# Attention scores of a three-layer kernel: fp32 on four row groups in place of three bf16 parts, and rotary pair exchange by a matmul

## The chip, the cores and the metric

One core of a Trainium2 chip runs the whole program. The metric is device time in microseconds for one execution. TensorE is called PE, VectorE DVE, ScalarE ACT, GpSimd POOL and the engine that issues the transfers SP.

## What is computed

The input is 16 sequences of 512 tokens and 256 features in fp32. A mixture-of-experts layer (64 experts, top 6, and a shared feed-forward), an attention layer and a second mixture-of-experts layer follow each other, each behind a layer norm and added to its input. The change is in the attention:

```python
q = (x @ wq).reshape(B, T, H, D)          # B 16, T 512, H 16, D 16
lat = x @ w_down
k = (lat @ wk_up).reshape(B, T, H, D)
v = (lat @ wv_up).reshape(B, T, H, D)
q = _apply_rope(q, cos, sin); k = _apply_rope(k, cos, sin)
scores = jnp.einsum('bqhd,bkhd->bhqk', q, k) * scale
pages = jnp.arange(T) // PAGE_SIZE        # 64
allowed = pages[None, :] <= pages[:, None]
scores = jnp.where(allowed[None, None], scores, jnp.finfo(scores.dtype).min)
attn = jax.nn.softmax(scores, axis=-1)
out = jnp.einsum('bhqk,bkhd->bqhd', attn, v).reshape(B, T, E)
return out @ wo
```

## The kernel before

The program runs five stages in turn: route and shared feed-forward, experts, attention, and the first two again. Attention (function `attention`, from L914) takes one sequence, called a batch, at a time. It is a software pipeline over three batches: in the turn of batch b it computes the probabilities and outputs of b, the row maxima of b + 1, and the projections and rotation of b + 2.

All engines walk the same list of steps (`TURNS`, L828). Twelve of its turns are the same list `FULL_TURN`, made by `place`, which spreads the main steps by shares and puts the others at fractions written by hand (`PROJECT`, `VALUES`, `TAIL`, `MAXIMA`). Each engine runs its part of every step in that order and skips what is not its own.

The scores are computed twice. A step `S1` (pass of maxima, L1346) computes scores with queries on the rows of one PSUM bank of 128 x 512 fp32, and DVE reduces them to the row maxima (L1259, L1254). A step `S2` (pass of probabilities, L1358) computes the transposed scores with the negated maxima added as further rows of the contraction; ACT takes the exponential from the bank into `a_probs` (L1161). Only allowed tiles are computed. For a quad of four heads, group A is four banks (512 columns each), group B four banks (pieces of 384 and 128 columns) and group C two banks (two pieces of 256), thus 10 banks a quad and 40 a pass. `PV` (L1374) multiplies the probabilities of a group by the values: four heads at a time on the four groups of 32 columns of PE, each 128 rows deep, in fp32. `OUT`, `AT` and `WO` transpose, normalise and project the result.

Score banks and the banks of all other steps but PV come from one ring of six PSUM banks (`p_ring`, in the trace a_p_ring). Before PE writes a bank, it waits until its reader, six uses ago, is done.

The scores of before are bf16 matmuls. Query and key are each split into three bf16 parts, high, middle and low: `HIGH` (ACT cast L1206, POOL subtraction L1123), `SPLIT` (ACT cast L1210, POOL subtraction L1130). SP then writes 2 x 6 copies of parts for each half of the heads (`STACK`) into `p_qs` and `p_ks`, so that a head's 16 features fill 96 rows and one contraction of 100 or 103 rows sums the six products. The negated maxima go through three parts too (`NEG`, five small POOL instructions from L1091; `MAX`, four bf16 transposes on PE at L1412, an ACT copy L1198 and three transfers).

For rotation, ACT copies a projection from PSUM to `a_qk` (L1177). `SWAP` then exchanges pairs of rows by a shuffle on DVE (L1270, behind a one-element copy L1269 that carries the wait), and POOL multiplies by sine and cosine and adds (L1113, L1114, L1116).

Of the kernel before, what the change touches and what calls it, by code (L numbers as in the profile page):

```python
# [5 lines left out]
BF16 = mybir.dt.bfloat16  # L6
# [6 lines left out]
P = 128  # L13
# [513 lines left out]
def experts(nc, w, dram, accs, tag, to, pre=None):  # L527

    with ExitStack() as ctx:
# [169 lines left out]
GROUPS = "ABC"
GROUP_BANKS = {"A": 4, "B": 4, "C": 2}


def score_pieces(group, n):

    if group == "A":
        return [(n, 3, 0, 512)]
    if group == "B":
        return [(n, 2, 0, 384), (n, 0, 384, 128)]  # L710
    return [(2 * n, 1, 0, 256), (2 * n + 1, 1, 256, 256)]


def banks_of(kind, quad, group):
    return [(kind, quad, group, k) for k in range(GROUP_BANKS[group])]


def quads_maxima(quads):
    return [s for g in quads for x in GROUPS for s in banks_of("S1", g, x)]

# [14 lines left out]
ALL_MAXIMA = quads_maxima(range(QUADS))  # L735
MAXIMA = ([((n + 0.5) / len(ALL_MAXIMA), step) for n, step in enumerate(ALL_MAXIMA)]
          + [(0.58, ("NEG", 0)), (0.75, ("MAX", 0))])
LATE_MAXIMA = [(0.02, ("NEG", 1)), (0.15, ("MAX", 1))]


def quads_probs(first, last):

    steps = []
    for g in range(first, last):
        steps += banks_of("S2", g, "A")
        if g > first:
            steps += [("PV", g - 1, "C")]
        steps += banks_of("S2", g, "B") + [("PV", g, "A")]
        if g > first:
            steps += [("OUT", g - 1)]  # L750
        steps += banks_of("S2", g, "C") + [("PV", g, "B")]
    return steps + [("PV", last - 1, "C")]


OUTPUTS = quads_probs(0, QUADS)
SHARE = {"S1": 6, "S2": 6, "PV": 4, "OUT": 2, "NEG": 0, "MAX": 1}

# [14 lines left out]
def with_stacks(steps):  # L772

    out = list(steps)
    for half in range(2):
        at = max(out.index(("S2", 2 * half + 1, "C", GROUP_BANKS["C"] - 1)), out.index(("SPLIT", K_TILES[half])))
        out.insert(at + 1, ("STACK", half))
    return out


ENTERING = PROJECT + NEXT_INPUT
FULL_TURN = with_stacks(place(OUTPUTS, VALUES + TAIL + ENTERING + MAXIMA + LATE_MAXIMA))


# [8 lines left out]
def from_to(first, last, steps):  # L793
# [4 lines left out]
FIRST_INPUT = of_batch(-2, [("XT", 0), ("XT", 1), ("Q", 0), ("LAT", 0), ("SWAP", 0), ("K", 0), ("SWAP", 1),  # L798
                            ("Q", 1), ("K", 1), ("SWAP", 2), ("HIGH", 0), ("HIGH", 1), ("SPLIT", 0), ("SPLIT", 1),
                            ("STACK", 0), ("SWAP", 3), ("SUM",), ("STATS", 0), ("STATS", 1), ("STATS", 2), ("STATS", 3),  # L800
                            ("NORM",)])
FIRST_SCORES = steps_of(
    from_to(0.0, 0.36, of_batch(-1, quads_maxima(range(2))))
    + from_to(0.36, 0.72, of_batch(-1, quads_maxima(range(2, QUADS))))
    + from_to(0.58, 1.0, of_batch(0, quads_probs(0, 2)))
    + at_places(-2, [(0.032, ("HIGH", 2)), (0.052, ("HIGH", 3)), (0.082, ("SPLIT", 2)), (0.112, ("SPLIT", 3)),
                     (0.113, ("STACK", 1))])
    + at_places(0, [(0.74, ("NEG", 1)), (0.82, ("MAX", 1))])
    + at_places(-1, [(0.01, ("V", 0)), (0.03, ("V", 1)), (0.05, ("XT", 0)), (0.08, ("XT", 1)), (0.11, ("LAT", 0)),
                     (0.15, ("Q", 0)), (0.365, ("NEG", 0)), (0.37, ("SWAP", 0)), (0.20, ("K", 0)), (0.38, ("SWAP", 1)),  # L810
                     (0.42, ("HIGH", 0)), (0.33, ("Q", 1)), (0.39, ("K", 1)), (0.40, ("MAX", 0)), (0.46, ("HIGH", 1)),
                     (0.49, ("SPLIT", 0)), (0.53, ("SPLIT", 1)), (0.54, ("SWAP", 2)), (0.56, ("STACK", 0)),
                     (0.62, ("SWAP", 3)), (0.68, ("HIGH", 2)), (0.78, ("SUM",)), (0.80, ("HIGH", 3)),
# [799 lines left out]
```

## Time and profile before

| what | value |
|---|---|
| median of 3 runs | 2078.44 us (2070.83 to 2088.26) |
| the profiled execution | 2082.85 us, its span 2081.1 us |
| granted PE clock, mean of the span | 0.951 of full |
| busy: PE, DVE, ACT, POOL | 86%, 60%, 51%, 42% |
| attention, from its first instruction to its last output matmuls | 573 to 1420 us of the span |

A busy PE is an engine with at least one matmul in flight. A matmul's record runs on after its last column went in, so what one costs in a stream is the distance between two starts. A line of the trace names output <- inputs, then the shape.

### The profile page before, as it was taken

The page shows a single profiled execution, that of the slowest core. Times are in us where ns is not written, and L with a number is a line of the kernel's source. Part 1 is how long each engine was busy: PE and PEld are TensorE (multiplying, and loading weights), DVE is VectorE, ACT ScalarE, POOL GpSimd, SP SyncE. Part 2 cuts the span into 40 slices and gives each one's busy share as a digit, 9 for nine tenths or more (in the row PEclk, how much of TensorE's full clock was granted, in tenths as well). Part 3 has the DMA queues.
Part 4 walks back from the last instruction along what each step waited for, and adds up shares of the span by engine and source line. Part 5 has one row for each costly group of instructions (what it writes and reads, how often), then busy time and mean ns, then how long its engine had stood idle before and what let it go on. Part 6 is the DMA issues. An engine that isn't in the chain of part 4 may idle for free. (4 is left out here: it accounts for less than half of the span.)

```text
span 2081.1 us, 33794 instructions
## 1 busy us (share of the span) xinstructions
PE 1787.1 (86%) x11330; PEld 1141.7 (55%) x11330; DVE 1253.2 (60%) x3079; ACT 1071.1 (51%) x2132; POOL 871.6 (42%) x938
## 2 busy tenths in 40 slices
PE   5999997999737899999999999996999999866773
PEld 3656655888622344445545444553556656755672
DVE  4878885443345677777777777761878877322221
ACT  4766763111024577777777777773667765100000
POOL 1101101688736566666666665500101100555553
PEclk9999998999967899999999999997999999999986
DMA  2443533999734333434444444312233431777763
GB/s 82 129 129 128 161 130 107 254 260 260 154 102 122 112 113 114 113 113 113 121 125 130 131 119 113 95 41 83 79 92 105 130 114 53 202 189 183 179 164 40
DMA packets 218233, 269.71 MB, mean 130 GB/s; under 512 B 18378, under 2 KB 185322, under 8 KB 218094
## 3 DMA queue, kind: packets, MB, share of 16 engines
q1 hardware_dynamic: 193518, 230.20, 36.6%
q0 software_dynamic: 24576, 37.77, 9.8%
q8 instruction: 74, 1.21, 0.3%
q14 instruction: 65, 0.53, 0.1%
HBM read 136.17 MB, written 80.25 MB: 104 GB/s over the span
## 5 line engine op out<-in xcount | busy, mean ns | idle before, releaser
L1259 DVE TENSOR_REDUCE a_smax<-a_p_ring 128x1 f32<-128x512 f32 (+2 forms) x768 | 353.8, 505 | 153.6 <-PE a_p_ring L1346 148.5
L1161 ACT ACTIVATE a_probs<-a_p_ring 128x512 f32<-128x512 f32 x640 | 363.8, 606 | 104.1 <-PE a_p_ring L1358 102.4
L1346 PE MATMUL a_p_ring<-p_ks,p_qs 100*128 100x512 bf16 (+3 forms) x1024 | 247.4, 306 | 45.9 <-ACT a_probs L1161 20.6
L611 ACT ACTIVATE e_silu<-e_p_up 88x256 f32<-88x256 f32 x128 | 48.6, 380 | 458.7 <-PE e_p_up L653 360.8
L653 PE MATMUL e_p_up<-e_xT,h_w 128*88 128x128 f32 x2048 | 259.1, 282 | 0.0
L47 POOL TENSOR_TENSOR f_rstd<-f_mv,eps 128x4 f32<-128x4 f32 x32 | 25.6, 799 | 554.2 <-DVE f_mv L41 549.6
L1358 PE MATMUL a_p_ring<-p_qs,p_ks 103*128 103x512 bf16 (+3 forms) x1024 | 244.2, 305 | 7.0 <-ACT a_probs L1161 6.7
L653 PEld LDWEIGHTS e_p_up<-e_xT,h_w 128*88 128x88 f32 x2048 | 243.3, 164 | 0.2
L455 PE MATMUL f_p_up<-f_xnT,f_ws1T 128*128 128x512 f32 x384 | 187.7, 612 | 1.5 <-ACT f_xnT L250 1.5
L575 POOL DMA_INDIRECT e_got<-rows,slot_token x128 | 126.5, 988 | 145.0 <-issue 135.3
L625 DVE TENSOR_TENSOR e_hidden<-e_silu,e_p_up 88x256 f32<-88x256 f32 x128 | 53.4, 417 | 221.5 <-ACT e_silu L611 165.3
L496 PE MATMUL f_p_z<-f_ws2T,f_hidden 128*128 128x256 f32 (+1 forms) x768 | 184.1, 390 | 1.7 <-DVE f_hidden L343 1.7
L1374 PE MATMUL a_p_out<-a_probs,p_v 128*32 128x512 f32 (+3 forms) x2048 | 176.8, 445 | 6.3 <-ACT a_probs L1161 6.3
L455 PE MATMUL f_p_up<-f_xnT,f_ws3T 128*128 128x512 f32 x384 | 181.4, 595 | 0.0
L1346 PEld LDWEIGHTS a_p_ring<-p_ks,p_qs 100*128 100x128 bf16 x1024 | 88.2, 99 | 154.6 <-issue 57.7
L496 PEld LDWEIGHTS f_p_z<-f_ws2T,f_hidden 128*128 128x128 f32 (+1 forms) x768 | 146.4, 194 | 34.8 <-issue 14.2
L581 POOL DMA_INDIRECT out<-e_y,slot_token x64 | 101.5, 1586 | 121.3 <-DMA out<-e_y,slot_token 118.0
L1358 PEld LDWEIGHTS a_p_ring<-p_qs,p_ks 103*128 103x128 bf16 x1024 | 85.9, 98 | 112.6 <-issue 50.1
L1113 POOL TENSOR_TENSOR a_swapped<-a_swapped,p_sin 128x512 f32<-128x512 f32 x62 | 79.1, 1276 | 152.6 <-DVE a_swapped L1270 152.5
L645 PE MATMUL e_p_turn<-ident,e_got 128*128 128x128 f32 x256 | 55.3, 299 | 98.4 <-DMA e_got<-rows,slot_token 97.6
L660 PE MATMUL e_p_y<-h_w,e_hidden 88*128 88x256 f32 x512 | 136.3, 389 | 0.1
L455 PEld LDWEIGHTS f_p_up<-f_xnT,f_ws3T 128*128 128x128 f32 x384 | 73.7, 192 | 93.5 <-issue 93.5
(142 smaller groups left out, 3243.4 us busy)
## 6 DMA issues: line engine op xcount, KB each, us to landing
h_w<-w_in SPq DMA_DIRECT2D x128, 352.0 KB
p_qs<-a_parts SPq DMA_DIRECT2D x192, 128.0 KB, 2.5
p_ks<-a_parts SPq DMA_DIRECT2D x192, 128.0 KB, 2.5
h_w<-w_in SPq DMA_DIRECT2D x128, 176.0 KB
rows<-f_row SPq DMA_DIRECT2D x32, 640.0 KB, 6.9
h_x<-x_in SPq DMA_DIRECT2D x16, 512.0 KB, 5.9
acc<-h_x SPq DMA_DIRECT2D x16, 512.0 KB, 2.8
acc<-blank SPq DMA_DIRECT2D x16, 512.0 KB, 4.0
```

The source lines that it names most:

```text
L455: ins = nc.tensor.matmul(p_up[n][g][0:m, :], ws[:, h, j * P:j * P + m], xnT[:, h, :], start=(h == 0), stop=(h == DC - 1))
L496: ins = nc.tensor.matmul(p_z[:, s, :], hidden[j][0:m, t * P:(t + 1) * P], ws2T[0:m, j, :], start=(j == 0), stop=(j == 2))
L575: nc.gpsimd.indirect_dma_start(out=got[s][:], out_offset=None, in_=dram.rows, in_offset=bass.IndirectOffsetOnAxis(ap=w.slot_token[:, e:e + ...
L581: nc.gpsimd.indirect_dma_start(out=accs[e % len(accs)], out_offset=bass.IndirectOffsetOnAxis(ap=w.slot_token[:, e:e + 1].bitcast(U32), axi ...
L653: ins = nc.tensor.matmul(p_up[s % 2][0:IH, g, :], w13[s][:, h, g * IH:(g + 1) * IH], xT[s % 2][:, h, :], start=(h == 0), stop=(h == DC - 1))
L660: ins = nc.tensor.matmul(p_y[s % 2][:], hidden[s % 2][:, g, :], w2[s][:, g, :], start=(g == 0), stop=(g == 1))
L1113: nc.gpsimd.tensor_tensor(swapped[r % 2][:], swapped[r % 2][:], sin[:], ALU.mult)
L1161: nc.scalar.activation(to[:], p_score[s][:], ACT.Exp, scale=SCALE).then_inc(score_free[s], 1)
L1259: ins = nc.vector.tensor_reduce(smax[:, t, 4 * g + h:4 * g + h + 1], p_score[s][:, at:at + length], AX.X, ALU.max)
L1346: ins = nc.tensor.matmul(p_score[s][:, at:at + length], qs[1 - u][0:SR + MASK, 4 * g + h, t * P:(t + 1) * P], ks[1 - u][0:SR + MASK, 4 * g ...
L1358: ins = nc.tensor.matmul(p_score[s][:, at:at + length], ks[u][0:SR + MASK + TOP, 4 * g + h, t * P:(t + 1) * P], qs[u][0:SR + MASK + TOP, 4 ...
L1374: ins = nc.tensor.matmul(p_out[g % OUT_BANKS][h * HP:(h + 1) * HP, t * P:T], v[u][:, t, 4 * g + h, :], probs[k][:, at:at + length], start= ...
```

## The change

Scores become fp32 matmuls with a contraction of 20 (maxima) or 21 (probabilities) rows: 16 features, 4 rows of mask and, for probabilities, one row for the maxima. Four heads of a quad lie at rows 0, 32, 64 and 96 of `p_qs` and `p_ks`, one in each of PE's four groups of 32 rows. A step `SS` is a burst: two banks of the maxima pass (heads 0, 1) and two of the probabilities pass (heads 2, 3), then a second burst with the heads exchanged. PE waits for all four banks before the first matmul of a burst. Group C now holds a head's tiles of two quads, so that all bursts are four banks. There are 20 bursts of 4 banks in a full turn, as there were 80 banks before.

Gone are `HIGH`, `SPLIT` and `NEG`; `STACK` is four transfers of fp32 rows per tile (16 a batch, 24 before), and `p_qs` and `p_ks` have three buffers instead of two. The maxima are transposed by fp32 matmuls with 8 columns of output rows (`MAX`), and one transfer carries them instead of three. `SWAP` is an fp32 matmul of `a_qk` with a permutation (`p_pairs`) into a ring bank, and an ACT copy from it to `a_swapped`; DVE's shuffle is gone. The ring stays at six banks, and `a_probs` grows from 10 to 12.

```diff
-    return [(2 * n, 1, 0, 256), (2 * n + 1, 1, 256, 256)]
+    return [(0, 1, 0, 256), (1, 1, 256, 256)]
...
+ORDER = [("A", 0), ("C", 0), ("B", 0), ("A", 1), ("B", 1)]
+def bursts(maxima, probs, group, second):
+    if probs is None:
+        return [("SS", maxima + (group, second, (0, 1, 2, 3)), None)]
+    if maxima is None:
+        return [("SS", None, (probs, group, second, (0, 1, 2, 3)))]
+    return [("SS", maxima + (group, second, (0, 1)), (probs, group, second, (2, 3))),
+            ("SS", maxima + (group, second, (2, 3)), (probs, group, second, (0, 1)))]
...
-    pre.qs = [sb(f"qs{u}", [P, H, T], BF16) for u in range(2)]
+    pre.qs = [sb(f"qs{u}", [P, QUADS, T]) for u in range(BUFFERS)]
...
+                    for h in range(GROUP):
+                        sp.dma_start(to[group_rows(h, 0, HD), 2 * e:2 * e + 2, :],
+                                     qk[r][group_rows(h, 0, HP), :]).then_inc(stack_loaded[e], 16)
...
+                            for _, s, used, _, _, _, _, _ in tiles:
+                                wait_count(pe, score_free[s], used)
+                            for q, block, at, length in score_pieces(group):
+                                for h, s, used, which, queries, keys, rows, quad in tiles:
+                                    of = group_rows(h, 0, rows)
+                                    if which == "maxima":
+                                        ins = nc.tensor.matmul(p_score[s][:, at:at + length],
+                                                               queries[of, quad + q, block * P:(block + 1) * P],
+                                                               keys[of, quad + q, 0:length], start=True, stop=True)
+                                    else:
+                                        t = NT - 1 - block
+                                        ins = nc.tensor.matmul(p_score[s][:, at:at + length],
+                                                               keys[of, quad + q, t * P:(t + 1) * P],
+                                                               queries[of, quad + q, t * P:T], start=True, stop=True)
+                                    if at + length == T:
+                                        ins.then_inc(score_ready[s], 1)
...
-                                ins = nc.tensor.transpose(p_misc[m][:, t * P // 2:(t + 1) * P // 2].bitcast(BF16),
-                                                          smax_parts[e][:, t, :], ident16[:])
+                                ins = nc.tensor.matmul(p_misc[m][0:H // 2, t * P:(t + 1) * P],
+                                                       smax[:, t, e * H // 2:(e + 1) * H // 2], w.ident[:],
+                                                       start=True, stop=True)
...
+                        elif kind == "SWAP":
+                            r = step[1]
+                            m = take_misc()
+                            wait_read(("Q" if r in Q_TILES else "K", r // 2))
+                            ins = nc.tensor.matmul(p_misc[m][:], pre.pairs[:], qk[r][:], start=True, stop=True)
+                            ins.then_inc(misc_ready[m], 1)
```

On PE, in the second half of a full turn, this stood in the program of before for group B of a quad (L1358 probabilities, L1346 maxima; the number behind a_p_ring is the bank):

```order
L1358 MATMUL a_p_ring1<-p_qs0,p_ks0 128x384
L1358 MATMUL a_p_ring1<-p_qs0,p_ks0 128x128
L1346 MATMUL a_p_ring2<-p_ks1,p_qs1 128x384
L1346 MATMUL a_p_ring2<-p_ks1,p_qs1 128x128
L1358 MATMUL a_p_ring3<-p_qs0,p_ks0 128x384
L1358 MATMUL a_p_ring3<-p_qs0,p_ks0 128x128
L1346 MATMUL a_p_ring4<-p_ks1,p_qs1 128x384
L1346 MATMUL a_p_ring4<-p_ks1,p_qs1 128x128
```

The same place of the changed program, two bursts one behind the other (L1255 maxima, L1260 probabilities):

```order
L1255 MATMUL a_p_ring1<-p_ks2,p_qs2 128x384
L1255 MATMUL a_p_ring3<-p_ks2,p_qs2 128x384
L1260 MATMUL a_p_ring2<-p_qs1,p_ks1 128x384
L1260 MATMUL a_p_ring4<-p_qs1,p_ks1 128x384
L1255 MATMUL a_p_ring1<-p_ks2,p_qs2 128x128
L1255 MATMUL a_p_ring3<-p_ks2,p_qs2 128x128
L1260 MATMUL a_p_ring2<-p_qs1,p_ks1 128x128
L1260 MATMUL a_p_ring4<-p_qs1,p_ks1 128x128
L1255 MATMUL a_p_ring5<-p_ks2,p_qs2 128x384
L1255 MATMUL a_p_ring1<-p_ks2,p_qs2 128x384
L1260 MATMUL a_p_ring0<-p_qs1,p_ks1 128x384
L1260 MATMUL a_p_ring2<-p_qs1,p_ks1 128x384
```

Before, a bank is asked for as each pair of pieces comes up, and is the one used six steps ago. Now the second burst asks at once for banks 5, 1, 0 and 2, of which 1 and 2 were written by the burst just ahead of it.

In the first half of a turn PE now has, between and behind the two bursts of group B of the first quad, the pair exchange (L1346 of the changed kernel; L1296 is AT):

```order
L1260 MATMUL a_p_ring3<-p_qs1,p_ks1 128x128
L1260 MATMUL a_p_ring5<-p_qs1,p_ks1 128x128
L1346 MATMUL a_p_ring0<-a_qk0,p_pairs 128x512
L1255 MATMUL a_p_ring1<-p_ks2,p_qs2 128x384
L1255 MATMUL a_p_ring3<-p_ks2,p_qs2 128x384
...
L1260 MATMUL a_p_ring4<-p_qs1,p_ks1 128x128
L1346 MATMUL a_p_ring5<-a_qk1,p_pairs 128x512
L1296 MATMUL a_p_ring0<-ident,a_attn 128x128 x4
```

Before, the exchange stood on DVE, between reductions, and took no bank:

```order
L1259 TENSOR_REDUCE a_smax<-a_p_ring2 128x1 x2
L1269 COPY a_wait_here<-p_ident16 128x1
L1270 STREAM_SHUFFLE a_swapped0<-a_qk0 128x512
L1259 TENSOR_REDUCE a_smax<-a_p_ring5 128x1 x2
```

So four fp32 matmuls of 512 columns a batch moved onto PE and four copies onto ACT, and each takes one of the six ring banks.

## Rows read from the trace of the kernel before

**Rows 1.** The page, busy time, share and instructions of each engine.

```profile
PE 1787.1 (86%) x11330; PEld 1141.7 (55%) x11330; DVE 1253.2 (60%) x3079; ACT 1071.1 (51%) x2132; POOL 871.6 (42%) x938
```

**Rows 2.** Timeline of ACT, one instruction in two turns: start us, us, engine, line.

```profile
725.76 0.59 ACT L1181 COPY a_latT<-a_p_ring 128x512 f32<-128x512 f32 x1 [0.85 <-PE a_p_ring L1428]
...
1309.68 0.59 ACT L1181 COPY a_latT<-a_p_ring 128x512 f32<-128x512 f32 x1 [0.85 <-PE a_p_ring L1428]
```

**Rows 3.** One stretch: us, then busy PE, PEld, DVE, ACT, POOL, clock, DMA.

```profile
860.00:909.00 49.00, 46.57 (x344) 24.23 (x336) 35.03 (x86) 36.05 (x72) 30.54 (x36) 1.00 0.42 120
```

**Rows 4.** Timeline of PE in the attention, 901 to 910 us.

```profile
901.00 1.07 PE L1374 MATMUL a_p_out<-a_probs,p_v 128*32 128x384 f32 x16
902.00 0.39 PE L1358 MATMUL a_p_ring<-p_qs,p_ks 103*128 103x512 bf16 x1
...
902.70 0.38 PE L1412 MATMUL a_p_ring<-p_ident,p_smax_parts 128*128 128x128 bf16 x4
902.92 0.38 PE L1358 MATMUL a_p_ring<-p_qs,p_ks 103*128 103x512 bf16 x1
903.14 0.38 PE L1346 MATMUL a_p_ring<-p_ks,p_qs 100*128 100x512 bf16 x1
...
905.17 0.64 PE L1374 MATMUL a_p_out<-a_probs,p_v 128*32 128x256 f32 x8
905.74 0.39 PE L1358 MATMUL a_p_ring<-p_qs,p_ks 103*128 103x384 bf16 x2
...
908.09 1.06 PE L1374 MATMUL a_p_out<-a_probs,p_v 128*32 128x512 f32 x8
909.09 0.39 PE L1346 MATMUL a_p_ring<-p_ks,p_qs 100*128 100x384 bf16 x2
909.32 0.61 PE L1385 MATMUL a_p_ring<-ident,a_outT 128*128 128x128 f32 x4
909.76 0.38 PE L1358 MATMUL a_p_ring<-p_qs,p_ks 103*128 103x256 bf16 x2
```

**Rows 5.** Timeline of PE: fp32 matmuls of 512, 128 and 256 columns.

```profile
151.70 1.88 PE L455 MATMUL f_p_up<-f_xnT,f_ws1T 128*128 128x512 f32 x4
153.42 1.88 PE L455 MATMUL f_p_up<-f_xnT,f_ws3T 128*128 128x512 f32 x4
...
451.96 1.26 PE L653 MATMUL e_p_up<-e_xT,h_w 128*88 128x128 f32 x10
...
1326.92 1.94 PE L1403 MATMUL a_p_ring<-p_wo,a_attnT 128*128 128x256 f32 x8
```

**Rows 6.** PV's own work in stretches of 0.08 us: us, then PE, PEld, ACT.

```profile
908.08:908.16 0.08, 0.07 (x4) 0.07 (x8) 0.00 (x0) 1.00 0.00 0
...
908.56:908.64 0.08, 0.08 (x8) 0.00 (x0) 0.00 (x0) 1.00 0.00 0
```

**Rows 7.** Timeline of PE's weight loads: four fp32 loads of 128 columns.

```profile
167.34 0.32 PEld L464 LDWEIGHTS f_p_gate<-ident,f_logitsT 64*128 64x128 f32 x4 [0.33 <-issue]
```

**Rows 8.** DVE and ACT in 800 to 1200 us by form: busy us, mean ns.

```profile
L1259 DVE TENSOR_REDUCE a_smax<-a_p_ring 128x1 f32<-128x512 f32 x134 | 89.4, 683 | 33.6 <-PE a_p_ring L1346 33.2
...
L1270 DVE STREAM_SHUFFLE a_swapped<-a_qk 128x512 f32<-128x512 f32 x32 | 23.6, 739 | 0.3 <-issue 0.3
...
L1161 ACT ACTIVATE a_probs<-a_p_ring 128x512 f32<-128x512 f32 x332 | 190.5, 604 | 52.8 <-PE a_p_ring L1358 52.0
...
L1206 ACT CAST a_parts<-a_qk 128x512 bf16<-128x512 f32 x34 | 21.2, 623 | 0.2 <-POOL a_qk L1116 0.2
...
L1177 ACT COPY a_qk<-a_p_ring 128x512 f32<-128x512 f32 x32 | 19.0, 594 | 15.8 <-PE a_p_ring L1428 13.2 <-PE a_p_ring L1435 2.6
```

**Rows 9.** Timeline of DVE: the two reductions of a bank of group B.

```profile
909.52 0.76 DVE L1259 TENSOR_REDUCE a_smax<-a_p_ring 128x1 f32<-128x384 f32 x2 [1.11 <-PE a_p_ring L1346]
```

**Rows 10.** The page, POOL's first subtraction.

```profile
L1123 POOL TENSOR_TENSOR a_qk<-a_qk,a_parts 128x512 f32<-128x512 f32 x62 | 71.1, 1159 | 15.3 <-ACT a_parts L1206 15.3
```

**Rows 11.** Timeline of PE: the first scores of the attention.

```profile
609.27 0.61 PE L1346 MATMUL a_p_ring<-p_ks,p_qs 100*128 100x512 bf16 x1 [11.11 <-DMA p_ks<-a_parts]
```

More of the change, by code:

```diff
@@ new lines, in passes @@
+def passes(maxima, probs, entering=False):
+    steps = []
+    for group, second in ORDER:
+        steps += bursts(maxima, probs, group, second)
+        if probs is None:
+            continue
+        if (group, second) == ("A", 0) and entering:
+            steps += [("PV", probs - 1, "B", 1)]
+        elif (group, second) == ("C", 0):
+            steps += [("PV", probs, "A", 0)] + [("OUT", 2 * probs - 1)] * entering
+        elif (group, second) == ("B", 0):
+            steps += [("PV", probs, "C", 0)]
+        elif (group, second) == ("A", 1):
+            steps += [("PV", probs, "B", 0)]
+        elif (group, second) == ("B", 1):
+            steps += [("PV", probs, "A", 1), ("PV", probs, "C", 1), ("OUT", 2 * probs)]
+    return steps
@@ L734 @@
 TAIL = [(0.11, ("OUT", QUADS - 1)), (0.25, ("AT", 0)), (0.30, ("AT", 1)), (0.44, ("WO", 0)), (0.53, ("WO", 1))]
[L735 to L756, printed above, removed]
+MAXIMA = [(0.56, ("MAX", 0))]
+LATE_MAXIMA = [(0.08, ("MAX", 1))]
+SHARE = {"SS": 4, "PV": 1, "OUT": 1}
 def steps_of(placed):
@@ L769, in place @@
     return steps_of(spread + list(placed))
[L772 to L782, printed above, removed]
 def of_batch(b, steps):
@@ L818, in with_stack @@
-def with_stack(half, steps):
-    out = list(steps)
-    at = max(out.index(("S2", 2 * half + 1, "C", GROUP_BANKS["C"] - 1)), out.index(("SPLIT", K_TILES[half])))
-    return out[:at + 1] + [("STACK", half)] + out[at + 1:]
-SECOND_SCORES = place(quads_probs(2, QUADS), VALUES + ENTERING + MAXIMA + [(0.06, ("OUT", 1))])
-SECOND_SCORES = with_stack(1, SECOND_SCORES)
-SECOND_SCORES.insert(SECOND_SCORES.index(("SPLIT", K_TILES[0])) + 1, ("STACK", 0))
+    from_to(0.0, 0.34, of_batch(0, passes((0, 0), None)))
@@ L828 @@
+SECOND_SCORES = place(passes((1, 0), None) + passes((1, 1), 1) + [("PV", 1, "B", 1)],
+                      VALUES + ENTERING + [(-0.01, ("MAX", 1)), (0.45, ("MAX", 0))])
 TURNS = ([(b, [step]) for b, step in FIRST_INPUT + FIRST_SCORES]
@@ L875, in open_attention, with group_rows @@
     return pre
-def load_mask(sp, dram, pre):
-    sp.dma_start(pre.mask32, dram.mask).then_inc(pre.mask_loaded, 16)
+def group_rows(h, first, last):
+    return slice(HP * h + first, HP * h + last)
 def load_attention(sp, w, dram, pre):
@@ L966, in attention, with maxima, take_banks, probs_at @@
         result_stored = [sem(f"result_stored{n}") for n in range(2)]
-        def maxima(step, b, u):
-            return (0, b + 1, 1 - u) if step[1] == 0 else (1, b, u)
+        def maxima(step, b):
+            return (0, b + 1) if step[1] == 0 else (1, b)
         def batch_of(step, b):
             return b - 1 if step == TAIL[0][1] else b
+        def take_banks(step, scores):
+            of_maxima, of_probs = [], []
+            for n in range(GROUP):
+                if step[2] is None or (step[1] is not None and n % 2 == 0):
+                    of_maxima.append(scores.next())
+                else:
+                    of_probs.append(scores.next())
+            return (list(zip(step[1][-1], of_maxima)) if step[1] else [],
+                    list(zip(step[2][-1], of_probs)) if step[2] else [])
+        def probs_at(group):
+            return {"A": 0, "B": GROUP, "C": 2 * GROUP}[group]
         def turns(eng, turn):
@@ L1218, in _ @@
             def _(dve):
-                swap_pairs = [i ^ 8 for i in range(32)]
                 def statistics(n, t):
```

413 lines of the change are left out of this document (154 added, 259 removed).

## The prediction

> **What bounds the kernel now.** I read the busy line of the page first. PE is at 86% of the span and DVE, ACT and POOL are at 60, 51 and 42% [rows 1]. The change touches only the attention, so I next looked for its period. One instruction that runs once a turn starts at 725.76 us and, 12 turns later, at 1309.68 us [rows 2]: 48.7 us a turn. In a stretch of 49 us inside it PE is busy for 46.6 us at clock 1.00 (2.4 GHz), DVE for 35.0, ACT for 36.1 and POOL for 30.5 [rows 3]. PE sets the turn, and the 2.4 us in which nothing is in flight are the visible waits.
>
> A busy share says little about what PE could still take, so I build its stream from distances between starts. One bf16 bank of 512 columns takes 0.22 us (902.92 to 903.14), and so do the pieces of a smaller bank [rows 4]. PV takes 1.00 us for group A (908.09 to 909.09), 1.00 for B (901.00 to 902.00) and 0.57 for C (905.17 to 905.74) [rows 4]. Four transposes take 0.44 us and the four bf16 transposes of the maxima 0.22 us [rows 4]. An fp32 matmul is two instructions, each of 512 columns 0.43 us (151.70 to 153.42 for four); for 256 columns (1.94 - 0.38) / 7 = 0.22 us, the 0.38 being the record of one; for 128 columns (1.26 - 0.28) / 9 = 0.11 us [rows 5].
>
> A turn holds 80 score banks, 17.6 us; four quads of PV, 10.3; 8 transposed banks (OUT, AT, XT), 3.5; 16 fp32 instructions of 512 columns (Q, K, latent), 6.9; 24 of 256 (V, WO), 5.3; two MAX steps, 0.4. The sum is 44.0 us. The turn takes 48.7, so 4.7 us are slack: 2.4 visible waits and 2.3 in changes between kinds of matmul.
>
> **Scores, 80 banks to 20 bursts.** No row shows row groups. The nearest is PV, which runs four heads on four column groups in fp32: four matmuls are in flight in its first 0.08 us and the second instructions join half-way [rows 6]. Eight instructions of 512 columns thus take 1.00 us, where one column group alone would need 8 x 0.43 = 3.4 us, and four at once 2 x 0.43 = 0.86. The 0.14 us more is the change of kind. A burst is the same eight instructions, so I take 1.0 us for it. From below it costs 0.86. From above, if the groups overlapped in pairs only, 1.7, and not at all, 3.4. Groups B and C have two pieces a burst, and each wants 8 weight loads of 128 columns. Four such loads take 0.32 us with 0.14 for the last record, so 0.06 us each [rows 7], 0.48 us for eight, which is more than the 0.21 us of a 128-column piece and about that of 256 columns (0.43). If loads don't overlap across groups, B's burst costs 0.64 + 0.48 = 1.1. I stay at 1.0: 20 x 1.0 = 20.0 us against 17.6, so **+2.4**, from -0.5 (20 x 0.86) to +5 at 1.13 a burst.
>
> The trace gives PV a gain of 3.4 / 1.00 over one group. The Trainium skill ("TensorE: Matmul & The Clock Gate", Measured speedup vs the span model) has 3.07 for four row groups of 512 columns. By that page a burst would be 3.4 / 3.07 = 1.1 us and a turn 2.2 us longer than mine, some 30 us in all; no run so far shows row groups.
>
> **Pair exchange.** Four fp32 matmuls of 512 columns on PE are 8 x 0.43 = **+3.4 us** a turn. Nothing hides this while PE sets the turn. **Maxima:** 8 fp32 instructions of 128 columns a step are 0.87 us for 0.22, twice a turn **+1.3**.
>
> **Relief of the others.** DVE loses 4 shuffles of 0.74 us [rows 8]. ACT loses 8 casts of 0.62 and gains 4 copies of 0.59 [rows 8], -2.6 us. POOL loses 8 large subtractions at about 1.16 us [rows 10], 9.3 us. STACK issues 16 transfers where it issued 24. I cost all these at nothing: the three engines have 13 us or more free in a turn [rows 3], and what hides them is PE. They would count only if PE's stream fell below theirs.
>
> PE's stream becomes 44.0 + 2.4 + 3.4 + 1.3 = **51.1 us**.
>
> **The added wait.** This is the step I rest most on. PE waits for four banks at once, out of six. As the order rows of the change show, a second burst directly behind the first wants the banks of the first one's first maxima tile and first probabilities tile. So it starts only when DVE and ACT have read one tile each. The four matmuls of a burst end together; then comes the tail of the record, 0.38 - 0.21 = 0.17 us, a reduction of 0.68 us [rows 8] (0.76 for a bank of B [rows 9]) and about 0.1 us of signalling, an estimate: 0.95 us, 1.03 for B. ACT's exponential, 0.60 [rows 8], hides beside it. The 0.14 us of change of kind in my burst falls away there, so 0.8 and 0.9 are added. Queued behind the waiting burst on PE is everything, PV and projections too.
>
> In a full turn, the second half has five such bare pairs: 3 x 0.8 + 2 x 0.9 = 4.2 us. In the first half other steps stand between: those with a projection of 1.7 us cover the wait, a pair exchange of 0.86 us does not, since it takes a bank itself and so asks for the third tile (a second maximum: 0.17 + 2 x 0.76 + 0.1 = 1.8 us, 0.9 uncovered), which happens twice, and V and XT leave 0.4: 2.2 us. Behind bursts followed only by a short PV (0.57) or by OUT some 0.7 more come. Sum 7.1 us, where the visible waits were 2.4: **+4.7**, from +1 (the signal is quicker and tiles end one after another) to +7.
>
> A turn is then 48.7 + 7.1 + 4.7 = 60.5 us, +11.8. Fourteen turns carry both passes with all or nearly all of the input steps: +165 us. Attention's start gets shorter: PE waits 11.1 us for the first stacked keys [rows 11], behind casts and subtractions which vanish. One chain of two casts (0.62) and two subtractions (1.16) is 3.6 us, and the two tiles of the first half follow one another: I take -10 us, from 0 to -20. The other four stages have the same instructions, so nothing.
>
> The profiled execution took 2082.85 us, 1.75 over its span and 4.4 over the median of 2078.44. Against the median: 2078.4 + 165 - 10 = 2233 us. I forecast 2233.
>
> The Trainium skill ("TensorEngine Tiling (Array Packing)", Key Properties) says that a change of tiling mode drains TensorE. Here the trace agrees: PV's 0.14 us. By that page every burst beside another kind pays, which the 1.0 us of a burst already holds.
>
> **Rivals.**
>
> *Work only, waits covered.* The ring wait hides, as DVE and ACT have time to spare. For it: both are under 75% busy in a turn. Against it: each bare pair has nothing of PE's between, whatever the load. The turn is then 48.7 + 7.1 + 0 to 1 = 56 us, +7.1 to 8: 2078 + 105 - 10 = 2173. With the cheapest burst, +4.2 + 0.5: about 2130. Together 22%.
>
> *Row groups overlap worse.* Bursts at 1.3 to 1.7 us, because loads or banks of different groups get in each other's way. For it: 128-column loads, four times as wide as PV's. Against: PV's eight loads start within 0.16 us [rows 6]. At 1.7 us a burst 14 us a turn more: 2430. At 1.3, 2315. 15% together. That they don't run side by side at all (3.4 us, +48 us a turn, near 2900) is the case where the change doesn't do what it says: 2%.
>
> *Faster.* The 4.7 us of slack is caused by the fine alternation of passes and by ACT's casts, POOL's chain and their in-order waits, and it goes. A turn is then PE's bare stream, with bursts at 0.86: 44.0 - 0.5 + 3.4 + 1.3 = 48.2 us, -0.5 each, and with 20 us from the start 2078 - 7 - 20 = 2051. It decides from a turn under 48.7 + 10 / 14 = 49.4 us on. For it: POOL and ACT lose most. Against: PE's visible waits are only 2.4 us a turn. 5%.
>
> **Chances and range.** My case holds 53%, with its own range 2195 to 2275; covered waits 22%; worse overlap 17%; faster 5%; within 1% (about what a measurement of this kernel can tell from no change) 3%, a mixture of cheapest burst, covered waits and a shorter start. The range 2125 to 2330 leaves out the faster case, no change, the two-by-two and serial cases. Chances: faster by over 1% 0.05, within 1% 0.03, slower 0.92.
>
> **What would show it.** Right: the period of a turn near 60 us; bursts of scores at about 1.0 us from start to start of the next kind; PE idle before L1255 after DVE's reductions for 5 us or more a turn; DVE and ACT less busy a turn than 35 and 36 us of 49; four matmuls in flight in a burst. Wrong: a turn under 52 us; bursts with one or two in flight; a bare pair whose second burst starts under 0.3 us after the first one's last column; ACT above 90% in the turn, which would make it the bound in PE's place.

## The result and the profile after

The changed kernel takes 2359.62 us (median of 4, 2350.42 to 2361.91), the kernel before 2078.61. The ratio is 1.1341, with a 95% interval of 1.1284 to 1.1398. The change costs about 280 us, and the interval is far from 1. The forecast was 2233 us in a range of 2125 to 2330, so slower was right and the size was not.

The page, busy time of each engine of the changed kernel, answers to [rows 1]:

```profile
PE 2010.9 (85%) x13634; PEld 1231.6 (52%) x13634; DVE 1205.2 (51%) x2881; ACT 1056.5 (45%) x2068; POOL 690.8 (29%) x654
```

The engines beside PE are relieved as expected, and PE has as large a share of a longer span. The starts of one instruction twelve turns apart give the turn, as in [rows 2] (timeline of ACT: start, us, engine):

```profile
743.05 0.59 ACT L1101 COPY a_latT<-a_p_ring 128x512 f32<-128x512 f32 x1 [0.76 <-PE a_p_ring L1332]
...
1548.28 0.59 ACT L1101 COPY a_latT<-a_p_ring 128x512 f32<-128x512 f32 x1 [0.76 <-PE a_p_ring L1332]
```

A turn is 67.1 us, where it was 48.7 before and 60.5 was forecast. The same twelve turns as one stretch, first of the kernel before and then of the changed one (us, busy PE, PEld, DVE, ACT, POOL, granted clock, DMA share, GB/s):

```profile
725.76:1309.68 583.92, 553.54 (x4034) 290.75 (x4033) 420.64 (x1032) 432.48 (x852) 364.12 (x420) 1.00 0.42 120
```

```profile
743.05:1548.28 805.23, 726.40 (x5762) 358.08 (x5761) 390.77 (x888) 423.08 (x805) 226.30 (x204) 0.92 0.19 55
```

Three things are read here. Time without a matmul in flight is span minus PE: 30.4 us before, 78.8 after, so 2.5 and 6.6 us a turn. The clock was 1.00 in all of the turns and is now 0.92 on average. And PE's busy time itself grew by (726.4 - 553.5) / 12 = 14.4 us a turn, of which part is only the slower clock.

The granted clock in these traces is at one of two levels, 2.4 GHz (1.00) or 1.2 GHz (0.50). In stretches of 2 us of one turn the fall is seen:

```profile
986.00:988.00 2.00, 1.01 (x21) 0.67 (x20) 1.74 (x5) 1.08 (x2) 0.00 (x0) 1.00 0.02 4
988.00:990.00 2.00, 1.73 (x28) 0.67 (x20) 1.42 (x4) 1.09 (x2) 0.00 (x0) 1.00 0.00 0
990.00:992.00 2.00, 1.19 (x12) 0.34 (x8) 1.62 (x3) 1.09 (x2) 0.00 (x0) 1.00 0.00 0
992.00:994.00 2.00, 2.00 (x20) 0.59 (x16) 1.59 (x6) 1.08 (x2) 1.31 (x3) 0.52 0.00 0
994.00:996.00 2.00, 2.00 (x24) 1.22 (x16) 0.00 (x0) 1.68 (x4) 0.27 (x2) 0.50 0.00 0
```

This is the second half of a turn, where burst follows burst with only PV and OUT between. What PE did there, on its timeline (L1255 maxima, L1260 probabilities, L1276 PV):

```profile
985.08 0.59 PE L1255 MATMUL a_p_ring<-p_ks,p_qs 20*128 20x384 f32 x2
...
987.21 0.59 PE L1255 MATMUL a_p_ring<-p_ks,p_qs 20*128 20x384 f32 x2 [0.99 <-DVE a_smax L1169]
...
989.20 0.70 PE L1255 MATMUL a_p_ring<-p_ks,p_qs 20*128 20x512 f32 x2 [0.27 <-DVE a_smax L1169]
...
991.16 0.70 PE L1255 MATMUL a_p_ring<-p_ks,p_qs 20*128 20x512 f32 x2 [0.81 <-DVE a_smax L1169]
```

The bracket is the forecast ring wait: the second burst of a bare pair (987.21 and 991.16 us) starts 0.8 to 1.0 us after anything was in flight, released by DVE's reduction.

One wait a turn is of another kind. The last bare pair of the turn is released by ACT, after 1.2 to 2.8 us, 19.1 us in the twelve turns. Here are ACT and PE in the next turn (L58 is the layer norm of a later input, the step `NORM`; L1075 the exponential):

```profile
1060.59 2.07 ACT L58 ACTIVATE a_x<-a_x,a_shift,a_rstd 128x256 f32<-128x256 f32 x4 [0.55 <-POOL a_shift L52]
1062.57 1.06 ACT L1075 ACTIVATE a_probs<-a_p_ring 128x512 f32<-128x512 f32 x2
```

```profile
1063.29 0.59 PE L1255 MATMUL a_p_ring<-p_ks,p_qs 20*128 20x384 f32 x2 [2.82 <-ACT a_probs L1075]
```

`NORM` stands in ACT's order ahead of the exponentials that free the ring, so PE waits for both. No run here moves `NORM`.

The prices of single steps, on the same view in the first half at full clock (L1352 is V, L1315 MAX, L1346 the pair exchange, L1296 AT):

```profile
1003.85 0.70 PE L1255 MATMUL a_p_ring<-p_ks,p_qs 20*128 20x512 f32 x2
...
1004.38 0.59 PE L1255 MATMUL a_p_ring<-p_ks,p_qs 20*128 20x512 f32 x2
...
1004.92 1.13 PE L1352 MATMUL a_p_ring<-p_wv,a_latT 128*128 128x256 f32 x4
...
1009.10 1.04 PE L1315 MATMUL a_p_ring<-ident,a_smax 128*8 128x128 f32 x8
1010.07 0.48 PE L1255 MATMUL a_p_ring<-p_ks,p_qs 20*128 20x256 f32 x2
...
1022.34 1.12 PE L1346 MATMUL a_p_ring<-a_qk,p_pairs 128*128 128x512 f32 x2
1023.30 0.60 PE L1296 MATMUL a_p_ring<-ident,a_attn 128*128 128x128 f32 x4
```

A burst takes 1.07 us (1003.85 to 1004.92), a MAX 0.97 and an exchange 0.96. Against before, a turn's stream grows by 20 x 1.07 - 17.6 = 3.8 us for scores, 4 x 0.96 = 3.8 for exchanges and 2 x (0.97 - 0.22) = 1.5 for the maxima: 9.1. Idle time adds 6.6 - 2.5 = 4.0. The clock adds 0.08 x 67.1 = 5.4, good to 0.3 us, as the clock is given to two digits. The sum is 18.5 us, and the turn grew by 18.4; that it closes so well is closer than its terms are known.

### The profile page after: what moved, and what is told of

It is laid out like the page before. It is cut to its first block and busy times, and to the rows that moved or that the text cites. A ratio compares the mean times of both kernels' runs of the same rounds, so it can differ in the third digit from the quotient of the medians.

```text
span 2359.7 us, 38087 instructions
## 1 busy us (share of the span) xinstructions
PE 2010.9 (85%) x13634; PEld 1231.6 (52%) x13634; DVE 1205.2 (51%) x2881; ACT 1056.5 (45%) x2068; POOL 690.8 (29%) x654
## 5 line engine op out<-in xcount | busy, mean ns | idle before, releaser
L1169 DVE TENSOR_REDUCE a_smax<-a_p_ring 128x1 f32<-128x512 f32 (+2 forms) x768 | 345.1, 506 | 344.4 <-PE a_p_ring L1255 320.2
L1075 ACT ACTIVATE a_probs<-a_p_ring 128x512 f32<-128x512 f32 x640 | 346.1, 595 | 315.9 <-PE a_p_ring L1260 315.9
L1255 PE MATMUL a_p_ring<-p_ks,p_qs 20*128 20x512 f32 (+3 forms) x2048 | 386.5, 498 | 110.1 <-DVE a_smax L1169 70.7
L1260 PE MATMUL a_p_ring<-p_qs,p_ks 21*128 21x384 f32 (+3 forms) x2048 | 385.6, 498 | 3.0 <-ACT a_probs L1075 2.8
L1255 PEld LDWEIGHTS a_p_ring<-p_ks,p_qs 20*128 20x128 f32 x2048 | 187.8, 200 | 273.8 <-issue 247.8
L652 PE MATMUL e_p_up<-e_xT,h_w 128*88 128x128 f32 x2048 | 267.1, 288 | 1.5 <-DMA h_w<-w_in 1.5
L610 ACT ACTIVATE e_silu<-e_p_up 88x256 f32<-88x256 f32 x128 | 48.7, 380 | 468.9 <-PE e_p_up L652 384.4
L652 PEld LDWEIGHTS e_p_up<-e_xT,h_w 128*88 128x88 f32 x2048 | 251.0, 168 | 1.9 <-DVE e_xT L620 1.7
L1276 PE MATMUL a_p_out<-a_probs,p_v 128*32 128x512 f32 (+3 forms) x2048 | 205.7, 511 | 0.2 <-ACT a_probs L1075 0.2
L1260 PEld LDWEIGHTS a_p_ring<-p_qs,p_ks 21*128 21x128 f32 x2048 | 178.7, 199 | 7.3 <-issue 6.5
L1276 PEld LDWEIGHTS a_p_out<-a_probs,p_v 128*32 128x32 f32 x2048 | 60.8, 120 | 122.5 <-issue 96.2
```

What stands on the lines that cost most here:

```text
L652: ins = nc.tensor.matmul(p_up[s % 2][0:IH, g, :], w13[s][:, h, g * IH:(g + 1) * IH], xT[s % 2][:, h, :], start=(h == 0), stop=(h == DC - 1))
L1075: nc.scalar.activation(probs[probs_at(step[2][1]) + h][:], p_score[s][:], ACT.Exp, scale=SCALE).then_inc(score_free[s], 1)
L1169: ins = nc.vector.tensor_reduce(smax[:, t, at_head:at_head + 1], p_score[s][:, at:at + length], AX.X, ALU.max)
L1255: ins = nc.tensor.matmul(p_score[s][:, at:at + length], queries[of, quad + q, block * P:(block + 1) * P], keys[of, quad + q, 0:length], st ...
L1260: ins = nc.tensor.matmul(p_score[s][:, at:at + length], keys[of, quad + q, t * P:(t + 1) * P], queries[of, quad + q, t * P:T], start=True, ...
L1276: ins = nc.tensor.matmul(p_out[g % OUT_BANKS][h * HP:(h + 1) * HP, t * P:T], v[b % 2][:, t, GROUP * g + h, :], probs[probs_at(group) + h][ ...
```

## The experiments

Two theories stood after the result. **Theory 1**: the clock falls behind gaps, and the gaps come from the wait for four banks. **Theory 2**: the clock falls because matmuls of 20 rows leave much of PE's array without work, whatever the gaps. (A full burst has four of them side by side, 82 of the 128 rows, where a score matmul of before had 100 or 103.) All measured values are against the kernel before, on the same chip. The experiments ran on different chips, so their medians are compared by the ratios. The stretch rows stand together behind the last experiment.

**e1_dve_swap.** The changed kernel, with the pair exchange given back to DVE.

```diff
+                            nc.vector.tensor_copy(wait_here[:], w.ones[:, 0:1])
+                            nc.vector.stream_shuffle(swapped[r % 2][:], qk[r][:], swap_pairs).then_inc(pairs_ready, 1)
...
-                            ins = nc.tensor.matmul(p_misc[m][:], pre.pairs[:], qk[r][:], start=True, stop=True)
```

> The changed kernel with the pair exchange back on VectorE (shuffle, as before the change), all else as changed. In the changed kernel a turn is 67.1 us, of which I read 61 us at full clock and about 6 us from stretches at half clock. Theory 1 (stream plus ring waits plus a clock that falls behind gaps): 3.8 us of TensorE work and two 0.5 us waits go from each turn, all in its first half, where the clock is full, so 62 to 63 us a turn and 14 x 4.5 = 60 us less: about 2300. Theory 2 (the exchange is the cause of most of the loss, through the ring banks that it takes): over 10 us a turn, below 2220. Rival 3: more gaps without the exchange let the clock fall in the first half too, then above 2340.

2337.6 us, ratio 1.1226 (1.1182 to 1.1270), 64.6 us a turn. Only 2.5 of the 3.8 us came back: idle time rose from 6.6 to 8.1 us a turn, which fits exchanges having covered a part of the ring waits, and the clock stayed low (0.91). It is between Theory 1's number and rival 3's. The exchange isn't the main cause.

**e2_before_pe_swap.** The kernel before, with that one part of the change.

```diff
-                            nc.vector.stream_shuffle(swapped[r % 2][:], qk[r][:], swap_pairs).then_inc(pairs_ready, 1)
...
+                            ins = nc.tensor.matmul(p_misc[m][:], pre.pairs[:], qk[r][:], start=True, stop=True)
```

> The kernel before with one part of the change alone: the pair exchange as an fp32 matmul with a permutation and an ACT copy from a ring bank, DVE's shuffle gone. Theory 1 (TensorE's stream sets the turn there too): +3.8 us of matmuls a turn, 48.7 to 52.5, 15 to 16 turns: 2078 + 58 = about 2136. Rival: the slack of 4.7 us a turn takes half of it: 2105. Rival with the clock: gaps don't grow, so it stays at 1.00 in the turns.

2123.7 us, ratio 1.0187 (1.0158 to 1.0216), 51.7 us a turn at clock 1.00. The part costs 3.0 us a turn: 3.8 of stream, of which idle time (2.5 to 1.7) gave back 0.8. The 36 us by which it is slower than the kernel before lie between Theory 1's 58 and the 27 of the rival, in which slack takes half. That it is slower at all with less idle time shows again that PE's stream sets the turn.

**e3_pv_between.** Each PV moved between the bursts of a pair.

```diff
-        steps += bursts(maxima, probs, group, second)
+        pair = bursts(maxima, probs, group, second)
+        steps += pair[:1]
...
+        steps += pair[1:]
```

> The changed kernel with each PV (and the OUT behind it) moved between the two bursts of a pair. No instruction is added or removed. Theory 1 (bare pairs cost a ring wait of 0.8 to 1.0 us each, and the clock falls behind the gaps that they make): the waits shrink from 6.3 us a turn to about 3, the clock stays at 1.00 or nearly, a turn is 67.1 - 3 - 5 = 59 us: about 2250. Theory 2 (the low clock comes from matmuls of only 20 rows, whatever the gaps): the clock stays at 0.91 in the turn, only 3 us a turn go: about 2315. Rival: the waits only move behind the bursts: no change, 2355.

2354.9 us, ratio 1.1287 (1.1227 to 1.1348): no difference from the change that can be told. Idle time is 6.3 us a turn. The waits moved to where one group's last burst now meets the next group's first, as the rival said. This points to the number of fillers in the second half as what counts, and not the side on which they stand.

**e4_fill.** Work added: one deep matmul ahead of each second burst of the second half.

```diff
+                            if of_maxima and of_probs and step[1][1] == 1 and step[1][4] == (2, 3):
+                                s, used = tiles[0][1], tiles[0][2]
+                                wait_count(pe, score_free[s], used)
+                                nc.tensor.matmul(p_score[s][:], wk[:, 0:P], pre.cos[:], start=True, stop=True)
```

> The changed kernel with one extra fp32 matmul of 128 rows and 512 columns (0.86 us) ahead of the second burst of each pair in the second half of the turn, into a bank which the burst overwrites: five a turn, work put where TensorE waits. Theory 1 (the clock falls behind gaps): the gaps are filled, the clock stays at 1.00, 6 us come back and 0 to 1.5 are lost: about 2290, faster by adding work. Theory 2 (the clock falls for the shallow matmuls): clock about as now, time 2360 to 2385. Rival: the fill costs its full 4.3 us a turn: 2420.

2326.3 us, ratio 1.1146 (1.1115 to 1.1176), below the change's 1.1341 without touching intervals. It has 4.3 us a turn of useless work more and is 2.2 us a turn faster. Idle time fell to 3.1 us and the clock rose to 0.98. The time is neither Theory 1's 2290 nor Theory 2's 2360 to 2385. The fill closes gaps and is 128 rows deep, so it doesn't tell the theories apart.

**e5_quick_maxima.** DVE reduces 64 columns of each piece, so most of the row maximum is left out.

```diff
-                                                                      p_score[s][:, at:at + length], AX.X, ALU.max)
+                                                                      p_score[s][:, at:at + 64], AX.X, ALU.max)
```

> The changed kernel with VectorE's reductions of the score banks cut to 64 columns a piece (32 of each half in group C): it leaves out the rest of the row maximum, so what is subtracted before the exponential is a smaller number. TensorE has the same matmuls; a bank of the maxima pass is free some 0.4 us earlier, while ACT's exponential (0.57 us) still holds the other. Theory 1 (the second burst waits for VectorE's read): the waits of 1 us shrink to some 0.8, waits for the third tile go, 6.4 us without a matmul become about 4.5, and with fewer gaps the clock rises somewhat: 67.1 to 63 us a turn, 2300. Rival (ACT or signalling holds the ring): 2350 or more.

2318.1 us, ratio 1.1130 (1.1095 to 1.1164), 63.3 us a turn, idle 5.2. DVE's busy time in the turns halved (391 to 181 us), the idle time fell by 1.3 us a turn, and the clock rose from 0.92 to 0.95 with the same matmuls in the same order. So the gaps do bear on the clock. DVE's read is part of the wait; what is left of it (62.8 us in the twelve turns) is released by ACT's exponential alone.

**e8_before_bursts.** The kernel before with bf16 scores of 100 rows, its full turns put in bursts with the wait for four banks. It asks for the wait without the shallow matmuls.

```diff
+            out += [("WAIT4",), ("S1", g, x, k), ("S2", g, x, k), ("S1", g, x, k + 1), ("S2", g, x, k + 1)]
...
+                        if kind == "WAIT4":
+                            for ahead in range(4):
+                                at = scores.n + ahead
+                                wait_count(pe, score_free[at % RING_BANKS], at // RING_BANKS)
```

> The kernel before, bf16 scores and the shuffle kept, in the 14 full turns put in bursts: S1, S2, S1, S2 in a row, and TensorE waits for all four banks ahead of them. It tells the wait from the kind of matmul. Theory 1 (the four-bank wait opens gaps of 0.9 us, and the clock falls behind gaps, whatever the matmul): period 48.7 to 55 or more, clock in the turn under 1.00. Theory 2 (low clock because only 20 of 128 rows work): clock stays at 1.00, period 52 to 53 by the waits alone, about 2140.

2131.7 us, ratio 1.0219 (1.0181 to 1.0256), 51.6 us a turn. The idle time doubled, from 2.5 to 5.1 us a turn, and the clock stayed at 0.99. This is close to Theory 2's outcome: the wait alone is worth its 2.5 us and little clock. But the clock did fall once in the twelve turns, behind a stretch with wide gaps:

```profile
917.00:920.00 3.00, 1.77 (x17) 0.54 (x13) 2.52 (x9) 2.87 (x6) 2.55 (x4) 1.00 0.53 164
920.00:923.00 3.00, 2.58 (x17) 1.37 (x14) 1.87 (x6) 2.46 (x6) 2.48 (x5) 0.61 0.04 8
923.00:926.00 3.00, 3.00 (x15) 0.75 (x14) 1.31 (x4) 2.90 (x6) 0.00 (x0) 0.50 0.00 0
```

All matmuls here are 100 rows deep or more, so gaps can bring a fall without any shallow work, if seldom.

**e9_spread.** The changed kernel's own instructions at other places in the turn: the second pair of projections and their exchanges go to the second half. `WO` moves slightly earlier, not later as the expectation has it.

```diff
+           (0.185, ("SWAP", 0)), (0.235, ("SWAP", 1)), (0.30, ("STACK", 0)), (0.39, ("STACK", 1)), (0.60, ("Q", 1)),
+           (0.70, ("K", 1)), (0.80, ("SWAP", 2)), (0.90, ("SWAP", 3)), (0.905, ("STACK", 2)), (0.985, ("STACK", 3))]
...
+TAIL = [(0.11, ("OUT", QUADS - 1)), (0.25, ("AT", 0)), (0.30, ("AT", 1)), (0.38, ("WO", 0)), (0.50, ("WO", 1))]
```

> The changed kernel with the same instructions and other places: the projections and exchanges of the second half of the heads (Q 1, K 1, SWAP 2, SWAP 3), with WO, move from the first half of a turn to stand between the two bursts of the bare pairs of the second half. Theory 1 (bare pairs cost the wait, and the gaps close together cost the clock): idle 6.4 to about 3 us, clock near 1.00, 58 to 60 us a turn: 2235 to 2260. Theory 2 (shallow matmuls cost the clock): clock still near 0.91 on average, 64 us a turn: 2320.

2265.9 us, ratio 1.0898 (1.0839 to 1.0956), 59.8 us a turn, idle 3.9, clock 1.00. This is Theory 1's outcome: a third of the loss was a matter of places (the ratio falls from 1.134 to 1.090). The moves also put deep matmuls (Q, K, exchanges, 128 rows) among the shallow ones, so Theory 2 as written falls, but "shallow work in a row" doesn't.

**e10_spread_dve.** e9's places with the exchange on DVE (both diffs above).

> The same new places and the pair exchange back on VectorE. Theory 1: 3.8 us of TensorE work a turn less than with the new places alone, but two fillers of bare pairs are gone and two waits of 0.9 us come back with the gaps: 56 to 58 us a turn, 2200 to 2230, still 6% slower than the kernel before, as its bursts and transposed maxima alone take 5 us a turn more. Theory 2: about 60 us a turn, 2260, clock near 0.91.

2316.2 us, ratio 1.1104 (1.1055 to 1.1153): 50 us slower than e9 with 3.8 us a turn less work on PE. A miss for the numbers of both theories (2200 to 2230, and 2260). Two fillers gone, idle time is back at 6.9 us a turn and the clock at 0.93. The exchanges, which cover waits and put deep work among the bursts, were worth more than their own time.

**e11_masks_late.** On top of e9: the 24 small transfers of mask rows moved behind the expert weights.

```diff
                         load_expert(sp, dram, to, LANES * q + s, s)
+                if pre:
+                    place_masks(sp, dram, pre)
```

> The kernel with the new places (e9_spread), and the 24 small transfers of mask rows issued behind the expert weights on the sync queue instead of ahead of them. Theory: these transfers hold up the weights of the first expert stage; attention starts at 581.5 us of the span where it started at 573.3 before the change, and with them moved it starts at 573 to 575: 7 to 8 us less, 2258. Rival: the first scores then wait for masks that now arrive late, and nothing is won: 2266.

2264.2 us, ratio 1.0865 (1.0812 to 1.0918), the same as e9. The time is the rival's, but not its reason: the first scores wait 2.6 us for their keys, as in e9. The eighth addition of the expert stage starts earlier (the first row below is e9's, the second e11's), but the attention still starts at 580.0 us, where it is 581.5 in e9.

```profile
401.41 1.59 POOL L580 DMA_INDIRECT acc<-e_y,slot_token  x1 [0.37 <-issue]
```

```profile
390.74 1.59 POOL L582 DMA_INDIRECT acc<-e_y,slot_token  x1 [0.64 <-DMA acc<-e_y,slot_token]
```

Of the 10.7 us won early only 1.5 were left at the end of the stage. Whether the moved transfers cost the rest there was not tried.

**e12_two_by_two.** The decisive one for the clock: bursts of two banks, so that hardly a gap is left while the work is shallower, 41 rows at a time where a pair of banks runs alone.

```diff
+                            parts = [tiles[0::2], tiles[1::2]] if of_maxima and of_probs else [tiles]
+                            for part, piece in [(p, c) for p in parts for c in score_pieces(group)]:
...
+                                    for _, s, used, _, _, _, _, _ in part:
+                                        wait_count(pe, score_free[s], used)
```

> The changed kernel with each mixed burst issued as two bursts of two banks, one of each pass, TensorE waiting only for the two; same matmuls, two row groups at work instead of four. Arithmetic: 20 bursts of 2 x 0.86 + 0.14 us are 37 us a turn where 21.4 stood, less the 6.6 us of idle that the first two tiles now cover, plus 0 to 3: a turn of 67.1 + 10 = 77 at the clock of now. Theory 1 (the clock needs few gaps only): clock at 1.00, 71 us, 2420. Theory 2 (depth matters too, two groups of 20 rows are 40 rows): clock at 0.9 or below although the gaps are gone, 79 us or more, over 2520.

2332.9 us, ratio 1.1198 (1.1147 to 1.1249), 65.7 us a turn. Both numbers were too high, since consecutive pairs of banks lie on other row groups and overlapped where their banks were free. The clock is the point. These are stretches of 3 us of the second half of a turn:

```profile
966.00:969.00 3.00, 3.00 (x29) 1.46 (x28) 2.53 (x7) 1.04 (x2) 0.00 (x0) 1.00 0.82 218
969.00:972.00 3.00, 3.00 (x36) 1.83 (x28) 2.91 (x10) 2.03 (x4) 0.00 (x0) 0.94 0.01 3
972.00:975.00 3.00, 3.00 (x16) 1.19 (x12) 0.91 (x4) 0.74 (x3) 0.00 (x0) 0.50 0.00 0
```

PE had a matmul in flight in every moment of these 9 us, and of the 9 before them, and the clock fell at 971.6 us all the same. (The tail of a record hides short pauses: the last 128-column matmul starts at 971.21 us and needs 0.11, and PV follows at 971.41.) So gaps of the size of the ring waits aren't needed for the fall, and Theory 1 in its strict form falls here.

The twelve turns of seven kernels, one row each, in the order e8_before_bursts, e9_spread, e12_two_by_two, e4_fill, e1_dve_swap, e2_before_pe_swap, e5_quick_maxima:

```profile
728.70:1348.18 619.48, 558.85 (x4034) 298.49 (x4033) 422.96 (x1032) 431.40 (x852) 363.43 (x420) 0.99 0.39 113
```

```profile
740.88:1458.37 717.49, 670.46 (x5762) 334.26 (x5761) 391.34 (x888) 418.79 (x804) 226.11 (x204) 1.00 0.22 62
```

```profile
736.27:1524.38 788.11, 769.81 (x5762) 396.44 (x5761) 388.34 (x888) 428.17 (x805) 226.25 (x204) 0.94 0.20 57
```

```profile
739.85:1519.19 779.34, 742.54 (x5882) 357.74 (x5881) 391.35 (x888) 423.16 (x805) 226.53 (x204) 0.98 0.20 57
```

```profile
749.86:1525.08 775.22, 678.13 (x5666) 337.94 (x5665) 427.32 (x1032) 395.71 (x756) 226.41 (x204) 0.91 0.20 58
```

```profile
726.70:1346.60 619.90, 599.23 (x4130) 309.47 (x4129) 387.77 (x888) 455.19 (x901) 364.40 (x420) 1.00 0.39 113
```

```profile
745.16:1504.41 759.25, 696.44 (x5762) 346.03 (x5761) 180.55 (x888) 422.29 (x804) 226.53 (x204) 0.95 0.21 59
```

Worked out from these rows, per turn (span, span minus PE, and one minus the clock times span, each by 12; the last is good to 0.3 us):

| kernel | turn | idle | lost to the clock | matmuls of the scores |
|---|---|---|---|---|
| before | 48.7 | 2.5 | 0 | 100 rows, bf16 |
| e8, bursts in before | 51.6 | 5.1 | 0.5 | 100 rows, bf16 |
| after | 67.1 | 6.6 | 5.4 | 4 groups of 20 rows |
| e12, bursts of two | 65.7 | 1.5 | 3.9 | 2 to 4 groups of 20 |
| e5, shorter reductions | 63.3 | 5.2 | 3.2 | 4 groups of 20 rows |
| e4, fill added | 64.9 | 3.1 | 1.3 | 4 groups, deep work between |
| e9, spread | 59.8 | 3.9 | 0 | 4 groups, deep work between |

Deep work with gaps kept the clock but for one fall (e8). Shallow work in pairs lost it without gaps (e12). Full bursts with gaps and few deep matmuls between lost most (after), the same bursts with shorter gaps less (e5), and with deep matmuls between them nothing (e9). So neither the gaps nor the matmuls of 20 rows in row groups explain all rows alone; each bears on the clock. Two things stay open. No run has full bursts of four without gaps, and none has shallow matmuls outside row groups, so the depth of the contraction isn't told apart from the use of row groups itself.

PE's busy time less what the clock took is the stream at full clock: 55.2 us a turn for after, 55.9 for e9, 46.1 for before and 46.1 for e8. That it moves by no more than 0.7 us with places or waits supports the split into stream, idle and clock.

The Trainium skill ("TensorE: Matmul & The Clock Gate", Why this matters for your kernels) advises to keep TensorE continuously busy for the full clock. By that advice e12 should have kept it. Its rows show the fall with PE busy throughout, and they decide.

## Why the prediction was wrong, step by step

**Right: what bounds.** PE sets the turn, and to take load off DVE, ACT and POOL is worth nothing by itself. They work less a turn after (32.6, 35.3 and 18.9 us), and the turn is longer. What does count is how long one read of a ring bank takes: e5 gained 3.8 us a turn by that.

**Right, a little small: the stream.** Forecast +7.1 us a turn, measured 9.1. A burst is 1.07 us and not 1.0, an exchange 0.96 and not 0.86, a `MAX` 0.97 and not 0.87. A change of kind paid behind these too would explain it; no run shows that by itself. The exchange, tried alone on the kernel before (e2), costs 3.0 us a turn. Four row groups do run side by side: 3.4 / 1.07 = 3.2 times one group. This is nearer to the 3.07 of the Trainium skill ("TensorE: Matmul & The Clock Gate", Measured speedup vs the span model) than to PV's 3.4. The lower bound of this term, -0.5 for 20 x 0.86, should read -0.4, which changes nothing.

**Right in kind, the size partly by luck: the added wait.** Forecast +4.7 us a turn of idle time, measured +4.0. The step I rested most on held for four of the five bare pairs of the second half: 0.81 to 0.99 us each, 3.6 together, released by DVE (the 0.1 us for signalling stood on no row, and the measured waits bear out the sum with it). The rest of the total is made of errors that offset each other. The fifth pair waits 1.6 us on average for ACT, and I had ACT's work hidden. The two places behind a pair exchange wait 0.53 us and not 0.9:

```profile
887.36 0.59 PE L1255 MATMUL a_p_ring<-p_ks,p_qs 20*128 20x384 f32 x2 [0.53 <-DVE a_smax L1169]
```

Behind V and XT nothing is seen where I had 0.4, and behind a short PV 0.27 where I had 0.7. e5 confirms that DVE's read is a part of the wait.

**Wrong: the sum was made at one clock.** Each price in "PE's stream becomes ... 51.1 us" was read from rows at clock 1.00, and the prediction used them in a turn whose work and gaps it had itself changed. It had no term for the clock. That term is 5.4 us a turn, 76 us over fourteen turns, and the largest part of the 127 us by which the forecast was short. The forecast knew both causes, the five gaps close together and the 20 rows, and drew from neither. None of its rivals held the clock.

**Wrong: the start.** Forecast -10 us. The attention's first instruction comes at 582.5 us instead of 573.3, and from there to the fourth latent projection (743.05 and 725.76) it takes 160.6 us instead of 152.5: +17 in all. The step that failed is that "the other four stages have the same instructions, so nothing": the attention's preparations are issued in the first expert stage, and they changed from 7 transfers for masks and ones to 24. The attention starts at 573.3, 575.0 and 575.8 us in the three kernels with the old preparations (before, e2, e8) and at 580.0 to 586.3 us in the nine with the new ones. e11 shows that moving the transfers behind the weights doesn't shorten the stage; what exactly costs the time is open. Inside the attention's start the wait for the first stacked keys got shorter, from 11.1 us [rows 11] to 2.6, so that part of the -10 was there:

```profile
614.64 1.14 PE L1255 MATMUL a_p_ring<-p_ks,p_qs 20*128 20x512 f32 x8 [2.62 <-DMA p_ks<-a_qk]
```

From these scores on, to the fourth latent projection, the changed kernel takes 128.4 us instead of 116.5, with the exchanges, bursts and waits of a turn in it.

The difference of the two spans, 278.6 us, lies thus: 9.2 us before the attention, 8.1 in its start, 221.3 in twelve turns and 40.0 behind them. Of the 40 us, two more such turns explain 37.

## What to carry to other kernels

Packing four small contractions into the row groups of PE gained 3.2 times in columns here and lost clock: a sum of durations at full clock is an estimate from below when the change makes the array's work shallower, and the granted clock of the stretch belongs in the forecast as a term of its own. Where such work can't be avoided, put deep matmuls between its bursts before removing anything; by the ratios e9 gained some 90 us by places alone, and e4 some 40 by adding useless work. A wait for several banks of a ring at once costs the read of the newest of them each time that nothing else stands between: here 0.8 to 1.0 us, forecast from the order rows and one duration. To see the other waits, read the order of the reading engines too: one long step of ACT ahead of its exponentials made the widest gap of the turn.

## What the runs showed that I had not expected

The clock fell to 0.50 in stretches in which PE was busy without a break (e12), and was 0.99 on average, with a single fall, with 5.1 us of gaps in 51.6 (e8).

Removing work from PE made a kernel slower: e10 has 3.8 us a turn less to do than e9 and takes 3.2 us a turn more.

Weight loads on four row groups overlap. In the changed kernel four fp32 loads of 128 columns start within 0.01 us and are done in 0.20 us, where four such loads in a row took 0.32 us [rows 7]:

```profile
985.83 0.19 PEld L1255 LDWEIGHTS a_p_ring<-p_ks,p_qs 20*128 20x128 f32 x2
985.84 0.19 PEld L1260 LDWEIGHTS a_p_ring<-p_qs,p_ks 21*128 21x128 f32 x2
```

So the loads aren't what makes group B's burst longer than 1.0 us. A burst of group A, which has half as many loads, is 1.07 us as well, and its first matmuls take 0.53 us to the second ones (1003.85 to 1004.38), against 0.43 for their columns.
